# A query chunk's division moved beside its second hot tile, and the normaliser's 1e-6 added by a product of one row on TensorE

### What is the reference?

```python
q = feature_map(x @ wq + bq)                    # feature_map(z) = elu(z) + 1, 8 heads of 32
kv = jnp.einsum('blhd,blhe->bhde', k, v)
k_sum = jnp.sum(k, axis=1)
qkv = jnp.einsum('blhd,bhde->blhe', q, kv)
normalizer = jnp.einsum('blhd,bhd->blh', q, k_sum) + 1e-06
out = (qkv / normalizer[..., None]).reshape(b, l, D_MODEL) @ wo + bo
# beside it, for each of 3 graph layers:
agg = jax.ops.segment_max(e, src, num_segments=N)
```

### Which lines change?

In the plan the division of chunk c moves from the step of hot tile 2c, behind that tile's reduction and ahead of the step's 8 merges, to the next step, behind those merges and ahead of hot tile 2c+1's reduction. The sum with 1e-6 leaves VectorE; a matmul with one row of weights (1e-6) and one row of ones, which is broadcast over the 400 columns, adds it into the normaliser's bank. The reciprocal then reads the bank (PSUM) instead of SBUF.

```diff
+        least = sbr("least", [1, P + 1])
...
+                    dve.memset(least[:, 0:P], 1e-6)
+                    dve.memset(least[:, P:P + 1], 1.0)
...
                 for g in range(H2):
                     for bank, w in ((2 - 2 * g, kv_bd), (3 - 2 * g, ks_bd)):
                         pe.matmul(ps[bank][:, 0:QC], w[:, g, :], q_pos[:, g, :], start=True, stop=False)
-                        mm = pe.matmul(ps[bank][:, 0:QC], w[:, g, :], q_exp[:, g, :], start=False, stop=True)
+                        mm = pe.matmul(ps[bank][:, 0:QC], w[:, g, :], q_exp[:, g, :], start=False, stop=w is kv_bd)
+                    mm = pe.matmul(ps[3 - 2 * g][:, 0:QC], least[:, 0:P], least[:, P:P + 1].broadcast_to([1, QC]), start=False, stop=True)
                     mm.then_inc(self.nd_ready, 1)
...
-                dve.tensor_scalar(den[:, g, :], ps[3 - 2 * g][:, 0:QC], 1e-6, None, ALU.add).then_inc(self.den_set, 1)
-                dve.wait_ge(self.den_set, 2 * n + 1)
-                dve.reciprocal(den[:, g, :], den[:, g, :]).then_inc(self.den_set, 1)
-                dve.wait_ge(self.den_set, 2 * n + 2)
+                dve.reciprocal(den[:, g, :], ps[3 - 2 * g][:, 0:QC]).then_inc(self.den_set, 1)
+                dve.wait_ge(self.den_set, n + 1)
                 dve.tensor_tensor(quot[:, g, :], ps[2 - 2 * g][:, 0:QC], den[:, g, :], ALU.mult
                                   ).then_inc(self.quot_ready, 1)
...
                 for c in range(NQ):
-                    plan[at] += [("hot", 2 * c), ("divide", c)]
-                    plan[at + 1] += [("hot", 2 * c + 1)]
+                    plan[at] += [("hot", 2 * c)]
+                    plan[at + 1] += [("divide", c), ("hot", 2 * c + 1)]
                     at, n = at + 3, n + 2
```

### What does the profiler show before the change?

How to read it: one execution, slowest core, us unless ns; L and a number is a source line. 1 busy time by engine, 2 the same in 40 slices (tenths; PEclk the granted TensorE clock), 3 DMA queues, 4 the chain that set the end, 5 groups by cost and what they waited for, 6 DMA issues and landing times. The chain is left out here.

```text
span 2614.9 us, 36970 instructions
## 1 busy us (share of the span) xinstructions
PE 1657.5 (63%) x9364; PEld 1175.8 (45%) x9365; DVE 1369.9 (52%) x3333; ACT 617.6 (24%) x1463; POOL 1012.5 (39%) x1038
## 2 busy tenths in 40 slices
PE   5517888545878775546765564546765663555998
PEld 3314555233555553434444443434434443453665
DVE  8836877633544444515654444515654444643665
ACT  1006777422110110442000000442000000641222
POOL 1030000064545545354554344344554345264333
PEclk9757999787888887778787776768787777557999
DMA  1045543132222222132232222122232222622433
GB/s 57 1 119 183 164 130 111 46 109 73 86 82 87 86 79 74 55 91 71 87 87 81 71 75 66 57 87 73 85 89 81 72 73 67 216 82 70 64 62 54
DMA packets 121978, 222.25 MB, mean 85 GB/s; under 512 B 24994, under 2 KB 75849, under 8 KB 121620
## 3 DMA queue, kind: packets, MB, share of 16 engines
q0 software_dynamic: 54144, 133.25, 18.7%
q1 hardware_dynamic: 67588, 87.78, 11.1%
q10 hardware_dynamic: 144, 0.13, 0.0%
HBM read 164.67 MB, written 56.81 MB: 85 GB/s over the span
## 5 line engine op out<-in xcount | busy, mean ns | idle before, releaser
L1494 POOL DMA_INDIRECT ring<-a_rows,tab x744 | 723.9, 973 | 761.6 <-DVE best L1557 545.6
L1403 PE MATMUL bank<-part,pick 128*128 128x256 bf16 x4200 | 615.9, 317 | 354.7 <-DVE hot_max L1536 275.2
L1403 PEld LDWEIGHTS bank<-part,pick 128*128 128x128 bf16 x4200 | 470.3, 113 | 515.6 <-issue 401.8
L1557 DVE TENSOR_TENSOR best<-best,ring 128x256 f32 x768 | 327.1, 426 | 344.4 <-issue 192.7
L1536 DVE TENSOR_REDUCE hot_max<-bank 128x256 f32<-128x2048 f32 x75 | 171.7, 2290 | 414.8 <-remote 331.6
L1011 POOL DMA_INDIRECT a_rows<-a_st,rowid x75 | 72.2, 963 | 414.5 <-DVE a_st L1004 389.9
L1649 ACT ACTIVATE agg_t<-bank 128x256 f32 (+1 forms) x75 | 27.4, 383 | 628.9 <-PE bank L1638 627.2
L1030 PE MATMUL bank<-w_ab,xs 128*128 128x256 f32 x300 | 87.3, 457 | 124.1 <-ACT xs L1621 79.0
L2143 POOL DMA_INDIRECT out<-yo,yid x52 | 81.2, 1561 | 138.4 <-DMA out<-yo,yid 104.1
L873 DVE TENSOR_SCALAR ohg<-code,gq,dv_e 125x512 f16<-125x512 f16 x400 | 131.7, 407 | 3.3 <-PE bank L708 3.3
L1030 PEld LDWEIGHTS bank<-w_ab,xs 128*128 128x128 f32 x300 | 68.8, 235 | 143.1 <-ACT b_rows L1044 66.2
(11 more groups left out here) (410 smaller groups left out, 2474.8 us busy)
## 6 DMA issues: line engine op xcount, KB each, us to landing
xb_dram<-pad_row SPq DMA_DIRECT2D x20, 1300.0 KB
wanted<-hot_dram SPq DMA_DIRECT2D x75, 256.0 KB
lo_bc<-lo_dram SPq DMA_DIRECT2D x20, 625.0 KB
ring<-a_rows,tab POOLq DMA_INDIRECT x744
w<-in_L_ffn_W SPq DMA_DIRECT2D x16, 512.0 KB
row<-xb_dram SPq DMA_DIRECT2D x56, 130.0 KB
xin<-x_perm POOLq DMA_DIRECT2D x1, 3212.5 KB, 16.5
xin<-in_x SPq DMA_DIRECT2D x1, 3072.0 KB
```

Of the source, the lines that this page charges most:

```text
L1403: mm = pe.matmul(banks[:, c0:c0 + D], pick1[p][:, u, k % KH * P:(k % KH + 1) * P], parts[i][:, u, :], start=u == blocks[0] and i == 0, sto ...
L1494: pool.indirect_dma_start(ring[s % K][:], None, a_rows[l], bass.IndirectOffsetOnAxis(ap=tab[:, s:s + 1].bitcast(U32), axis=0)).then_inc(la ...
L1557: dve.tensor_tensor(m, m, ring[k][:], ALU.max).then_inc(used, 1)
```

### How fast was the old version?

| what | before |
|---|---|
| median of 3 runs | 2622.75 us (2622.54 to 2624.23) |
| the profiled execution's own time | 2616.63 us |
| its span in the profile | 2614.9 us |
| granted TensorE clock, mean of the span | 0.792 |
| PE busy | 1657.5 us (63%) |
| DVE busy | 1369.9 us (52%) |
| POOL busy | 1012.5 us (39%) |
| L1494, the gathers into the ring | 744, mean 973 ns, 761.6 us idle before them |
| L1557, VectorE's merges of the ring | 768, mean 426 ns, 344.4 us idle before them |
| L1336, the sum with 1e-6 | 16, median 564 ns |
| L1338, the reciprocal | 16, median 2653 ns |
| L1340, the product with the reciprocal | 16, median 574 ns |
| L1301, a matmul of a chunk's sums, 128x400 f32 | 64, median 499 ns |

### What was predicted before the run?

VectorE's plan, together with GpSimd's gathers, sets the chunks' pace; shorter divisions and up to 7 us from the hold, against later quotient and mix, were taken as 3.5 us a chunk, 28 us in all: 2595 us, range 2566 to 2618.

### Did it help?

Run time stayed within half a per cent, up by 0.49%.

The changed kernel is slower: 2633.31 us (median of 29 runs) against 2621.43 us (29 runs), a ratio of 1.0049 with a 95% interval from 1.0035 to 1.0063. The medians lie 11.9 us apart; the ratio makes it 12.8 us. The profiled execution has a span of 2628.7 us, 13.8 us more than before.

What follows compares the result with a forecast made beforehand.

Steps and rivals of the forecast that it cites:

- a run of 16 gathers and a pause set a chunk's length: Query chunk: chain of reduction, division, first merges, sixteen gathers (20.0 us), last merges; 42.9 us between even reductions.
- each chunk's division gets 1.2 us shorter: VectorE's path: each half of a division loses a sum of about 0.6 us, nearly 10 us over 8 chunks.
- the one on the last merges and the gathers that feed them: Chunk's last eight merges: their gathers' issue begins some 2 us earlier without backlog; up to 7 us a chunk won.
- 9.70 us hold in front of the last merges: VectorE's wait before a chunk's last eight merges; if it shrinks, up to 7 us a chunk are won.
- a chain that is split by the eight gathers under the division: First merges come 7.6 us earlier, so eight gathers are issued under the division; the next eight wait for second-step merges.
- its counter-case: Long unbroken gather run under the division; a hold there costs about 3 us a chunk, 2647 us; slower 0.11.
- the last merges would cover the even tile's later start: Next even tile's products on TensorE start some 2 us later, which the chunk's last merges should cover.
- The two added products: Two matmuls a chunk on TensorE, at most 0.8 us, while VectorE is still picking; they shouldn't show.
- The strongest case for the other side: A hold like the 9.70 us falls on gathers under the division: about 3 us a chunk, 2647 us; slower 0.11.

### Why was the prediction wrong?

The forecast was a gain of 28 us; the kernel lost about 12. The main cause: in a query chunk the longest piece is a run of 16 gathers issued without a break, with a pause of VectorE and TensorE under it; it takes about 24 us from the merges that open it to the pause's end, in either kernel. A chunk has three steps of eight merges. With the division moved, the run is opened by the merges of the second step and no longer by those of the first, so that a step's merges and the odd tile's reduction, which lay under the run, now lie ahead of it, and only the last eight merges, which lay behind the pause, come under it. Before, the run was opened 14.2 us after a chunk's even reduction (that of hot tile 2c; the odd one is that of tile 2c+1), and 4.7 us of merges followed the pause: 42.9 us. After, it is opened at 20.4 us, and the next even reduction follows the pause at once: 44.2 us. Over the 8 chunks the traces show 42.6 and 44.2 us on average, 12.5 us in all, beside 11.9 us by the medians and 12.8 us by the ratio. That the opening sets the length is read from these sums, which come to 23.7 to 24.2 us from the opening to the pause's end in one chunk each of five kernels; that the pause needs the gathers was measured by leaving them out.

- *Read rightly:* that a run of 16 gathers and a pause set a chunk's length. With the second eight gathers of each chunk's run not issued the kernel took 0.9626 of before, and with no gathers in the chunks 0.953, at 30.0 us a chunk.
- *Read rightly, but lost again here:* that each chunk's division gets 1.2 us shorter. With only the 1e-6 moved to TensorE and the division in its old place, the chunks took 41.7 us on average, 0.9 us less than before, though the whole kernel's ratio of 1.0002 (0.9965 to 1.0039) doesn't resolve that. With the division moved, the odd tile's reduction begins 16.3 to 16.6 us after the even one, behind 1.09 to 1.33 us in which VectorE idles for TensorE, and the saving is gone. With the move alone it begins at 16.4 to 16.7 us without that idle time, and seven chunks of eight take 44.2 to 44.6 us, as in the whole change (the ratio of that whole kernel, 1.0011 with an interval of 0.9974 to 1.0047, doesn't resolve a loss).
- *The step that failed* is the one on the last merges and the gathers that feed them: "their issue now begins without a backlog, some 2 us earlier, and if the 9.70 us hold in front of the last merges shrinks, up to 7 us a chunk are won". The hold did shrink, to 2.98 us, but most of it was no wait of those merges alone (2.56 us of it stay with no gathers in the chunks). What went belongs to the run of 16: the gathers for the third step's merges and those for the next chunk's first merges now make up the run, and the pause came out behind the last merges, 10.81 us in front of the even reduction. The prediction counted on a chain that is split by the eight gathers under the division (1266.53 to 1275.52), and put an unbroken 16 only into its counter-case, under the division; it didn't ask whether the second step's merges would open one.
- *The other step that failed:* that the last merges would cover the even tile's later start. The products were to start some 2 us later. In the second chunk of each layer they did (23.6 us after the even reduction, against 21.2 to 21.6 us in all chunks before the change), in the others they started at 20.8 to 21.7 us. But in layer 1's second chunk the tile's products crawled on until 6.7 us behind the last merge, and the reduction began 4.1 us after that; in the first chunk they ended inside the merges by their rows, and the reduction still began 16.8 us later.
- *Sizes that were off:* the first merges after the even reduction were read as 13.7 us behind it in the kernel before, for 14.2 us, and were to come 7.6 us earlier; they came 10.1 us earlier, at 4.1 us. The second step's merges were to come about 1 us earlier and came 2.8 us earlier, and the quotient, forecast about 6 us late, was 3.9 us late. The two added products were to cost at most 0.8 us a chunk; by their rows in the kernel without gathers they take 0.94 us each. In chunks where the sums run just ahead of the odd tile (the first and the third of each layer) they can be part of VectorE's 1.2 to 1.3 us of idle time in front of the odd reduction; no run tried that apart.
- *The strongest case for the other side* had the right sign and the right kind of cause. It let a long hold fall on a run of gathers under the division, for 3 us a chunk and 2647 us. The pause stands ahead of the even reduction instead, and the change costs 1.6 us a chunk.

What the pause is made of stays partly open. It isn't the data of the second eight gathers alone: with these cut to an eighth of their rows six chunks of eight still took 44.1 to 44.2 us. The data of the first eight was never cut. It isn't TensorE's loop alone: without gathers the same loop runs without it. The Trainium skill, in "Runtime: NRT & Kernel Launch", section "Instruction fetch mechanics", says that a taken branch to a target outside the loaded window makes an engine wait for a fetch; TensorE's loop jumps once a chunk, and by that rule alone the pause would have stayed in the kernel without gathers, where it didn't appear. Whether a fetch that runs beside gathers is slow was not tried. Nor was it settled why one chunk of the kernel with the move alone (33.6 us), and the last chunk of each layer with the short gathers (34.8 and 34.7 us), went without the long pause.

### What carries over to other kernels?

When an engine's work is reordered, find the longest unbroken piece that another engine runs (here 16 gathers, 24 us with the pause), and ask which instruction opens it and what stands behind it, before and after. Work that lay under the piece and now lies ahead of its opening is paid in full (6.2 us here), and what lay behind it and now lies under it is won (4.7 us). A wait that looks like slack in front of one instruction may belong to the shared piece and move with it, so its shrinking there need not be a gain. And work saved on an engine counts only if no signal of another comes later: in the moved order a saving of 1.2 us a chunk became a wait of 1.1 to 1.3 us.

### What did the runs show of the hardware?

- The time from the end of a hot tile's products, by their rows, to the reduction that waits for them was 0.1 us where GpSimd had been idle for 15 us, and 16.8 or 4.1 us under a run of 16 gathers, in two chunks of one trace. The Trainium skill, in "Perfetto Trace Analysis", section "Summary: the profiler window per engine type", says that TensorE's reported end is an estimate and that a semaphore's propagation is hidden; the trace agrees that a reduction can begin long after the last product's row has ended; it doesn't show what the 16.8 us are made of.
- Under such a run both engines' own instructions slow down: TensorE had gaps of up to 2.46 us between two products in the changed kernel, and before the change VectorE stood still for 9.70 us in front of merges of which the first had been asked for 13 us earlier. Without gathers in the chunks TensorE's gaps were gone, and 2.56 us of VectorE's stayed.
- GpSimd needs 0.95 us and 0.30 us between for each gather of 128 rows, and a gather of 16 rows was hardly shorter, about 0.84 us, so cutting the rows of the last eight to an eighth shortened the run of 20 us by less than 1 us.
